# Values in natural layout, and the router's sums inside the last layer

### Which function is being tuned?

```python
x = x + conv_window_attention(_gn(x))            # 8 heads of 16 channels, windows of 64
t = _to_tokens(x)
# four layers; layers 1 and 3 work on rows rolled by 32 tokens
def helper(x, i):
    x = x + _swin(_ln(x, ln1g[i], ln1b[i]), ...) # 8 heads of 32 channels, windows of 64,
                                                 # scores = content + shifted relative logits
    h = _ln(x, ln2g[i], ln2b[i]) @ W1[i].T + b1[i]
    h = relu(_dwconv(h, Wdw[i], bdw[i]))
    return x + h @ W2[i].T + b2[i]
t = t + _L1_attn_ref(_ln_t(t), ...)
# experts, on u = _ln_t(t):
logits = mean(u, axis=tokens) @ Wr + br          # one choice of 2 of 8 experts per image
h = gelu(u @ W1[e] + b1[e]); y = h @ W2[e] + b2[e]
t = t + _layer_norm(sum_of_weighted_y + u, gamma, beta)
```

### What does the change do?

V is kept with the tokens of a tile on the partitions, one block of 33 columns per head, and without zeros. ScalarE evicts both tiles of a job in one instruction over 128 partitions. The windows of a block are assigned to the two halves of the partitions in another order, so that after the transpose the probabilities of a window lie on the same half as its rows of V; the value matmul has 64 rows and 33 columns, one per head and window. In the last layer each pass adds t to its result and stores the sum; the next pass takes the statistics, normalises, sums on TensorE and stores the normalised rows. The router's passes are gone but for the last pair's remainder, and the expert passes load both results. The last layer's rows stay rolled by 32, and the output stores undo it.

```diff
-        Vd = sb("Vd", [P, NW, HP, 2 * VC])
-        Vc = Vd[:, :, :, :].rearrange("p w a v -> p (w a v)")[:, 0:NW * HP * 2 * VCC]\
-            .rearrange("p (w a v) -> p w a v", w=NW, v=2 * VCC)
+        Vd = sb("Vd", [P, NT, H, VC])
+        Vc = Vd[:, :, :, :].rearrange("p n h v -> p (n h v)")[:, 0:NT * H * VCC]\
+            .rearrange("p (n h v) -> p n h v", n=NT, v=VCC)
+        spare = sb("spare", [P, 2, NT, C])
...
-        def set_v(eng, ops, v, d, n):
-
-            ops.memset(v[:, :, :, :], 0.0).then_inc(vd_set, 1)
-            eng.wait_ge(vd_set, n + 1)
-            for h2 in range(2):
-                last = ops.memset(v[WIN * h2:WIN * (h2 + 1), :, :, (d + 1) * h2 + d:(d + 1) * (h2 + 1)], 1.0)
-            last.then_inc(vd_set, 1)
-
-
-        def v_views(lt, k, w2, h2):
+        def set_v(ops, v, d):
+
+            ops.memset(v[:, :, :, d:d + 1], 1.0).then_inc(vd_set, 1)
+
+
+        def v_views(lt, k):
 
             v, d = (Vc, DC) if lt is None else (Vd, DH)
-            src = ps[k % 4][WIN * w2:WIN * (w2 + 1), 0:4 * HP * d].rearrange("p (j h a d) -> p j h a d", j=2, h=2, d=d)
-            return v[WIN * h2:WIN * (h2 + 1), 4 * k + w2:4 * k + 4:2, :, (d + 1) * h2:(d + 1) * h2 + d], src[:, :, h2]
-
-        def pe_start(pe, it, lt, job, k, after=False):
+            src = ps[k % 4][:, 0:2 * H * d].rearrange("p (n h d) -> p (n h) d", n=2, d=d)
+            return v[:, 2 * k:2 * k + 2, :, :].rearrange("p n h v -> p (n h) v")[:, :, 0:d], src
...
+        def segment(b, mw, g):
+            return 2 * TPB * b + TPB * g + mw
...
-            for j in range(TPB):
-                wp = b * TPB + j
-                src = relT[hp % 2][:, 2 * wp:2 * wp + 2, :].rearrange("p w t -> p (w t)")
-
-                dst = ps[1 + n % 3][:, j * P:(j + 1) * P].rearrange("p (h s) -> p s h", h=2)
-                nc.tensor.matmul(dst, src, ident[:], start=j == 0, stop=False, is_transpose=True, skip_group_check=True)
+            for mw in range(4):
+                w = 2 * (b * TPB + mw)
+                src = relT[hp % 2][:, w:w + 2, :].rearrange("p w t -> p (w t)")
+                dst = ps[1 + n % 3][:, :].rearrange("p (h x s) -> p x s h", h=2, s=WIN)[:, mw]
...
-            v, cols = (Vc, 2 * VCC) if lt is None else (Vd, 2 * VC)
+            apart(pe)
+            v, cols = (Vc, VCC) if lt is None else (Vd, VC)
             for j in range(TPB):
-                for w2 in range(2):
-                    w = 2 * (b * TPB + j) + w2
-                    last = nc.tensor.matmul(
-                        ps[6 + n % 2][WIN * w2:WIN * (w2 + 1), j * P:j * P + cols],
-                        PT[:, n % 2, j * P + WIN * w2:j * P + WIN * (w2 + 1)], v[:, w, hp, :],
-                        start=True, stop=True, skip_group_check=True)
+                for h in range(2):
+                    for w2 in range(2):
+                        r = slice(WIN * w2, WIN * (w2 + 1))
+                        a = (2 * h + j % 2) * P + WIN * (j // 2)
+                        last = nc.tensor.matmul(ps[6 + n % 2][r, j * P + h * cols:j * P + (h + 1) * cols],
+                                                PT[r, n % 2, a:a + WIN], v[r, b * TPB + j, 2 * hp + h, :],
+                                                start=True, stop=True, skip_group_check=True)
             last.then_inc(o_ready.sem, 1)
...
+                if n == USUM_AT and has_sum(p):
+                    pe.wait_ge(oT_taken.sem, oT_taken.of(it, lt, NB))
+                    pe_usum(pe, p - 1)
...
+        def pe_usum(pe, p):
+
+            pe.wait_ge(u_ready.sem, u_ready.at(p, NB))
+            for i in range(2):
+                for n in range(8):
+                    last = nc.tensor.matmul(ps[0][:, 2 * i:2 * i + 2], uu[:, 8 * i + n, :], ones[:, 0:2],
+                                            start=n == 0, stop=n == 7, skip_group_check=True)
+                last.then_inc(usum_ready.sem, 1)
...
-            with pe.Fori(0, pairs // 2) as j:
-                for q in range(2):
-                    b0 = j * 2 + q
-                    for i in range(2):
-                        pe.wait_ge(u_ready.sem, u_ready.at(b0, 2 * i + 2))
-                        for n in range(8):
-                            last = nc.tensor.matmul(ps[i][:, 0:2], un[q][:, 8 * i + n, :], ones[:, 0:2],
-                                                    start=n == 0, stop=n == 7)
-                        last.then_inc(usum_ready.sem, 1)
-                    pe.wait_ge(usum_taken.sem, usum_taken.at(b0, 2))
...
-                for h2 in range(2):
-                    dst, src = v_views(lt, k, 0, h2)
-                    last = nc.scalar.activation(dst, src, ACT.Copy)
-                last.then_inc(v_act.sem, 1)
+                dst, src = v_views(lt, k)
+                nc.scalar.activation(dst, src, ACT.Copy).then_inc(v_taken.sem, 1)
...
+        def dve_unorm(dve, p, b):
+            dve.wait_ge(m_rstd.sem, m_rstd.at(p, b + 1))
+            if b == 0:
+                dve.wait_ge(stored_u, p * 32 + 32)
+            for n in range(b * TPB, (b + 1) * TPB):
+                last = nc.vector.tensor_scalar(uu[:, n, :], tt[:, n, :], umv[:, n, 0:1], urstd[:, n:n + 1],
+                                               ALU.subtract, ALU.mult)
+            last.then_inc(u_ready.sem, 1)
...
-            if job == "V":
-                dve.wait_ge(v_ready.sem, v_ready.at(it, k + 1))
-                for h2 in range(2):
-                    dst, src = v_views(lt, k, 1, h2)
-                    last = nc.vector.tensor_copy(dst, src)
-                last.then_inc(v_dve.sem, 1)
...
+                if has_sum(p) and USTATS_AT <= n < USTATS_AT + NB:
+                    if n == USTATS_AT:
+                        dve.wait_ge(t2_ready.sem, t2_ready.at(p - 1, NB))
+                    dve_stats(dve, own, tt, n - USTATS_AT, m_stats, ustats, umv)
+                if has_sum(p) and UNORM_AT <= n < UNORM_AT + NB:
+                    dve_unorm(dve, p - 1, n - UNORM_AT)
...
+                if p is not None:
+                    if k == 0:
+                        dve.wait_ge(tt_in.sem, tt_in.at(p, 32))
+                    dve.wait_ge(xo_ready.sem, xo_ready.at(lt, k + 1))
+                    part = tt[:, k * TPB:(k + 1) * TPB, :].rearrange("p n c -> p (n c)")
+                    nc.vector.tensor_tensor(part, part, xb, ALU.add).then_inc(t2_ready.sem, 1)
...
-        def dve_u(dve, own, n, j, q):
-
-            dve.wait_ge(m_in[q].sem, m_in[q].at(j, 64))
-            own.made(nc.vector.tensor_tensor(t2[q], tm[q], xm[q][:, :, :], ALU.add))
-            own.wait()
-            for k in range(NB):
-                dve_stats(dve, own, t2[q], k, m_stats)
-            for k in range(NB):
-                dve_norm(dve, n, t2[q], un[q], k, m_rstd, u_ready)
...
-            if following:
-                dve_u(dve, own, pairs + b0 + 1, pairs // 2 + j + q, 1 - q)
-            dve.wait_ge(yo_free[q].sem, yo_free[q].at(j, 32))
+            dve.wait_ge(yo_free[q].sem, yo_free[q].at(j, 96))
...
-                for i in range(2):
-                    sp.dma_start(xm[q][:, i * 8:(i + 1) * 8, :], tile_rows(a_scr, b0 * (2 * ROWS) + i * ROWS))\
-                        .then_inc(m_in[q].sem, 16)
-                    sp.dma_start(tm[q][:, i * 8:(i + 1) * 8, :], tile_rows(t_scr, b0 * PTOK + i * TOK))\
-                        .then_inc(m_in[q].sem, 16)
+                for dst, src in ((un[q], u_scr), (t2[q], t2_scr)):
+                    for i in range(2):
+                        sp.dma_start(dst[:, i * 8:(i + 1) * 8, :], tile_rows(src, b0 * PTOK + i * TOK)).then_inc(m_in[q].sem, 16)
...
+                def last_pass(p, par):
+                    lt = p + (layers - 1) * pairs
+                    sp.wait_ge(xn_ready.sem, xn_ready.at(lt, NB))
+                    apart(sp)
+                    last = isinstance(p, int) and p == pairs - 1
+                    if not last:
+                        sp_load(sp, a_scr, (p + 1) * (2 * ROWS) + par * SHIFT, ROWS)
+                    if not has_sum(p):
+                        sp.wait_ge(stored_a, pairs * 32 + lt * 96)
+                    sp_load_xr(sp, a_scr, p * (2 * ROWS) + par * SHIFT, ROWS)
+                    if has_sum(p):
+                        sp.wait_ge(u_ready.sem, u_ready.at(p - 1, NB))
+                        apart(sp)
+                        store_pair(u_scr, p - 1, uu, stored_u)
+                        sp.wait_ge(stored_2, p * 32)
+                        apart(sp)
+                    for i in range(2):
+                        sp.dma_start(tt[:, i * 8:(i + 1) * 8, :], tile_rows(t_scr, p * (2 * TROWS) + i * TROWS + par * SHIFT))\
+                            .then_inc(tt_in.sem, 16)
+                    if last:
+                        sp.wait_ge(o_ready.sem, o_ready.at(lt + pairs, NSTEP))
+                        sp.wait_ge(stored_u, 64)
+                        load_moe(0, 0)
+                    sp.wait_ge(t2_ready.sem, t2_ready.at(p, NB))
+                    apart(sp)
```

(100 more changed lines are left out.)

201 lines of the change are left out of this document (112 added, 89 removed).

### Where does the old version spend its time?

The page is one execution under the profiler, slowest core; times in us unless marked ns, Lnnn a source line. Parts: engine busy times, 40 slices in busy tenths (PEclk is TensorE's granted clock), DMA queues, the critical chain, the costliest instruction groups (busy, mean ns, idle before and its releaser), DMA issues.

```text
span 5125.6 us, 171182 instructions
## 1 busy us (share of the span) xinstructions
PE 4526.3 (88%) x69572; PEld 3564.6 (70%) x69572; DVE 3809.7 (74%) x9225; ACT 2137.2 (42%) x3774; POOL 987.9 (19%) x1285
## 2 busy tenths in 40 slices
PE   7999789899988999898889999999899999996777
PEld 6777577777766777676667777777677777775555
DVE  7888777776777777776677777777777777777798
ACT  3333344444444444444444444444444444441232
POOL 3444111111111111111111111111111111103565
PEclk9999899998999999999999999999999999996788
DMA  2222211111111111111111111111111111114542
GB/s 63 65 65 69 57 44 44 44 44 44 44 50 47 44 44 44 44 44 44 50 47 44 44 44 44 44 44 50 47 44 44 44 44 44 44 36 108 133 110 70
DMA packets 401601, 271.86 MB, mean 53 GB/s; under 512 B 20125, under 2 KB 382869, under 8 KB 400885
## 3 DMA queue, kind: packets, MB, share of 16 engines
q1 hardware_dynamic: 380405, 194.26, 14.3%
q10 hardware_dynamic: 20480, 67.13, 5.6%
HBM read 133.40 MB, written 60.82 MB: 38 GB/s over the span
## 4 chain that ended last, share of the span: by engine, by line
PE 60%; DVE 15%; issue 11%; ACT 9%; DMA 2%; POOL 1%; ACTq 1%; SPq 1%; DVEq 0%; POOLq 0%
PE ps L535 12%; PE ps L587 7%; PE ps L612 7%; PE ps L599 6%; PE ps L571 5%; PE ps L485 5%; PE ps L517 4%; DVE Vd L1066 3%; ACT qf L828 3%; PE ps L551 3%; PE ps L459 2%; PE ps L430 2%; ACT kT L838 2%; PE ps L463 1%; PE ps L408 1%
## 5 line engine op out<-in xcount | busy, mean ns | idle before, releaser
L1108 DVE TENSOR_REDUCE mx<-ps 128x8 f32<-128x512 f32 x640 | 438.6, 685 | 548.5 <-PE ps L587 499.4
L535 PE MATMUL ps<-QA,RA 128*128 128x32 bf16 x8192 | 681.2, 178 | 77.2 <-ACT kT L838 28.5
L1369 POOL TENSOR_SCALAR rstd<-mv 128x4 f32<-128x4 f32 x384 | 99.3, 259 | 3357.4 <-DVE mv L1016 3335.5
L535 PEld LDWEIGHTS ps<-QA,RA 128*128 128x128 bf16 x8192 | 631.6, 97 | 118.9 <-issue 36.7
L896 ACT ACTIVATE PT<-ps 128x512 f32<-128x512 f32 x640 | 381.5, 596 | 777.2 <-PE ps L599 777.2
L535 PE MATMUL ps<-QA,RB 128*128 128x32 bf16 x8192 | 674.9, 178 | 12.8 <-issue 12.8
L535 PE MATMUL ps<-QC,RC 128*128 128x32 bf16 x8192 | 674.6, 178 | 1.5 <-issue 1.5
L535 PEld LDWEIGHTS ps<-QA,RB 128*128 128x128 bf16 x8192 | 634.2, 97 | 12.9 <-issue 11.6
L535 PEld LDWEIGHTS ps<-QC,RC 128*128 128x128 bf16 x8192 | 631.6, 97 | 2.6 <-issue 2.6
L1112 DVE TENSOR_TENSOR S<-ps,mx 128x512 f32<-128x512 f32 x640 | 442.5, 691 | 21.9
L612 PE MATMUL ps<-Vd,PT 128*64 128x66 f32 (+1 forms) x10240 | 445.4, 231 | 7.0 <-DVE osb L1125 2.7
(11 more groups left out here) (177 smaller groups left out, 9455.2 us busy)
## 6 DMA issues: line engine op xcount, KB each, us to landing
xs<-a_scr SPq DMA_DIRECT2D x80, 512.0 KB, 6.7
xr<-a_scr SPq DMA_DIRECT2D x80, 512.0 KB, 6.9
a_scr<-xr SPq DMA_DIRECT2D x64, 512.0 KB, 3.3
QC<-QA ACTq DMA_DIRECT2D x64, 256.0 KB, 3.7
QA<-QA ACTq DMA_DIRECT2D x64, 256.0 KB, 3.4
QC<-kE ACTq DMA_DIRECT2D x64, 256.0 KB, 3.6
QA<-kE ACTq DMA_DIRECT2D x64, 256.0 KB, 5.2
Vd<-t_scr SPq DMA_DIRECT2D x32, 512.0 KB, 6.9
```

What stands on the lines that cost most here:

```text
L535: last = nc.tensor.matmul(dst, r[:, hp, 2 * (WIN - 1 - t):2 * (2 * WIN - 1 - t)], q[:, hp // 2, hp % 2, t, :], start=i == 0, stop=i == 2, ...
L1108: own.made(nc.vector.tensor_reduce(mx[:, n % 2, :], bank, AX_X, ALU.max))
```

### What were the times without the change?

| | |
|---|---|
| median of 3 runs | 5128.93 us (5102.15 to 5129.75) |
| the profiled execution | 5127.41 us |
| its span | 5125.6 us, mean granted clock 0.93 |
| TensorE busy | 4526.3 us (88%) |
| VectorE busy | 3809.7 us (74%) |
| ScalarE busy | 2137.2 us (42%) |
| GpSimd busy | 987.9 us (19%) |
| chain that ended last | PE 60%, DVE 15%, issue 11%, ACT 9%, DMA 2% |

### What happened to the run time?

Slower: a run takes 1.6% more time than it did.

The kernel became slower: 5207.53 us median (5175.02 to 5222.76, four runs) against 5126.78 us, a ratio of 1.016 with a 95% interval of 1.010 to 1.022. The profiled execution took 5202.27 us.

What follows compares the result with a forecast made beforehand. It took TensorE to bound the layers (busy 831 of 900 us) and VectorE the expert stretch. Terms of -70 - 20 + 50 - 90 - 45 + 55 gave -120 us: 5005 us, between 4910 and 5100.

Steps and rivals of the forecast that it cites:

- Values, +50 us: Value matmuls in the layers: 16 smaller ones a step for 8, 348 ns becoming 400 or somewhat more; +50 us over 640 steps.
- The prediction's own worst case: Value matmuls: new ones keep 43 ns each, 696 ns for 348 a step, +220 us, kernel about 5180 us; slower given 0.09.
- V's evictions and VectorE's relief, -90 us: Evictions of V in the layers: TensorE's waits for VectorE's half mostly go, -70 us; VectorE's lost work perhaps -20 us more.
- the sum: Whole kernel, all terms added: -70 - 20 + 50 - 90 - 45 + 55 = -120 us.
- The tail, -135 us: Behind the last layer: router's stretch shrinks from 115 to some 25 us, -90; expert passes -6 a pair, -45 in all.
- The last layer, +55 us for the router's work: Last layer: seven passes with 12 to 15 us more VectorE and some 3 us more TensorE work, about +8 each, +55.

### Why was the prediction wrong?

It forecast 5005 us, 2.4% faster; the kernel took 5207.5 us, 1.6% slower. The main cause is the doubled number of value matmuls. Splitting each of them in two in the kernel before, with nothing else changed, cost 321 us (5123 to 5444 us); halving their number in the changed kernel, with the same output columns written, took away 336 us (5207.5 to 4872 us). Three kernels lead in steps from one to the other: +321 us for the doubled count, -171 for V's layout and evictions, -66 for the router's part. The steps add up because each starts where the last one ends, so their sum proves nothing; and the kernel between the last two steps, V's part with the old router, had times from 5253 to 5332 us, so that 171 and 66 can each be off by some tens of us.

- *Values, +50 us: the step that failed.* It took the new value matmul to cost what a score matmul costs, 25 ns, where the old one cost 43, both busy time over count; 8 old ones a step made 348 ns and 16 new ones 400. Two things are wrong in it. The smaller is the count: both prices are for one instruction of the trace, and a float32 matmul of the source is two of them. A step has 16 value instructions before (696 ns, which is 445.4 us over 640 steps) and 32 after, so that the term at its own prices is 32 x 25 = 800 ns for 696, some +70 us. The larger is the price: the 32 instructions are busy for 747.4 us in all, 36 ns each, +302 us. In the timeline they take 1.12 us from the first start to the last end, where 16 took 0.69 us. Halving the columns saved nothing (with 17 columns in the first attention or 33 in the layers: 1.11 and 1.12 us), nor did 32 rows for 64 (1.12 us). Scores are cheap by their order: issued head by head in place of the two heads in turn, they went from 0.69 to 0.97 us a step and the kernel took 190 us more. The values have no such turns. The prediction's own worst case, that the new matmuls keep the old price, came to +220 us, near the +302 us measured, but by luck: with both counts right it is 32 x 43 for 16 x 43 ns, some +445 us, and that did not happen either. Each of the 16 added instructions lengthened the step by 27 ns (0.43 us over 16). The Trainium skill has the warning, in "TensorEngine Tiling (Array Packing)", section Instruction Overhead: "Don't take tiling factor from a dimension that's already small", with about 60 cycles of overhead a matmul. The value matmuls here agree with the warning, at 29 ns from start to start on average whether 33 or 17 columns are streamed. Its figure does not fit the others: at the full clock, where 60 cycles of 2.4 GHz are 25 ns by estimate, score instructions start 15 ns apart on average, and sums with 128 columns of weights and 2 streamed 112 ns. The Trainium skill's "TensorE: Matmul & The Clock Gate", section Why this matters for your kernels, has a matmul of 32 rows take as long as one of 128, with the gain in concurrent tiles; the unchanged 1.12 us at 32 rows in place of 64 agrees.
- *V's evictions and VectorE's relief, -90 us: right in kind, priced at about half.* The forecast was that one ScalarE eviction over all partitions ends TensorE's waits for VectorE's half. At the same number of matmuls the new layout with one ScalarE eviction was 171 us faster (5444 to 5273 us), and giving VectorE its half back cost the changed kernel 212 us. TensorE's waits for V, 86 us, fell to 4 us. A wait that the sum left out went with them, that for K around the same evictions: 21 us before, none in the changed kernel, and 55 us with VectorE sharing again.
- *The tail, -135 us: held.* This was the end of the router's passes (-90) and shorter expert passes (-45). All behind the last layer went from 460.9 to 338.5 us, -122. An expert pair takes 36 us in place of 40, by the chain below; the sum had said 34. At every second pair stands a new wait of TensorE, for the experts' weights, 34.7 us in all.
- *The last layer, +55 us for the router's work: over-priced as far as can be seen, and yet the stage is 95 us longer.* With the router's part undone the last layer still took 1054.0 us, and with it 1065.7, for 970.8 before; the 12 us between the two are less than the 31 us by which layer 1 differed between the same two kernels. VectorE's 112 normalisations of 341 ns came on top of 690 us of work in 1054, and TensorE's sums took 29.1 us of busy time. The rest of the 95 us comes with the V part, and some of it with the clock: in this stage it was 0.90, with or without the router's work, for 0.95 before. With V's part alone, four of the stage's eight passes began with 14 us of which TensorE was busy for 9.0 to 10.2, and then had 27 us at the half clock.
- *The clock was not in the sum.* TensorE was busier (92% for 88%) and its granted clock lower, 0.95 for 0.98 in the first attention. Layer 1 ran in 1107.9 us at 0.92 in the changed kernel and in 1076.5 us at 0.95 in the one with V alone, with the same code. The cost of the doubled count is hardly a matter of the clock: with the value matmuls split and nothing else changed, their busy time grew by 290 us (445.4 to 735.8) of the 307 us by which the profiled execution grew, at a mean granted clock of 0.927 for 0.930. Why TensorE idled at the start of the last layer's passes, ahead of the half clock, stays open.

The chain behind the last layer in the changed kernel: start, length, what.

```profile
4975.29 3.20 DMA QC<-in_moe_b
4978.62 15.87 PE ps L752 x32
4994.49 14.30 PE ps L763 x128
5013.45 1.93 DVE work L1290 x4
...
5047.17 3.07 DMA QC<-in_moe_b
5050.37 15.84 PE ps L752 x32
```

From 4978.62 to 5050.37 us two pairs pass, 35.9 us each, and each such stretch begins behind a load of expert weights that TensorE waited for.

### What carries over to other kernels?

Price small matmuls by the length of their group from first start to last end in the timeline, not by busy time over count and not by columns times rows: here, at the full clock and with 64 columns of weights, 16 instructions took 0.66 to 0.69 us with 34 to 66 columns streamed and 64 to 128 rows, and 32 took 1.11 to 1.15 us with 17 to 33 columns streamed and 32 to 128 rows. Take the group from a kernel that issues it in the same order and with the same columns of weights: 32 took 0.69 us with two heads in turn, and 3.73 us with 128 columns of weights. Count price and number in the same unit, instructions of the trace or matmuls of the source. A layout that removes zeros but doubles the number of matmuls lost here, on a TensorE that is the bound, although no product with a zero was left in it. Where two heads or tiles can be issued in turn, keep the turns; and where one engine can evict all partitions in nearly the time it takes for half of them, a second engine's share can cost more in waits than it relieves (212 us here).

### What was unexpected of the hardware?

The order of identical float32 matmuls was worth 190 us: 32 score instructions of 32 rows and 64 columns took 0.69 us with two heads in turn and 0.97 us head by head. Of the 190 us, 171 are in the busy time of these instructions (413.2 to 584.2 us), part of them at a lower clock.

Streaming fewer columns or using fewer rows made a small float32 matmul no cheaper: 29 to 31 ns from start to start with 64 columns of weights. The router's sums, with 128 columns of weights and only 2 streamed, took 112 ns.

A ScalarE eviction of 64 partitions and 512 elements took 588 ns, one of 128 partitions 604 ns; two of 64 partitions and 256 elements took 378 ns each.

The mean granted clock fell in some stages where TensorE had more to do or took longer over it: from 0.98 to 0.95 in the first attention of the changed kernel, and from 0.93, 0.95 and 0.94 to 0.89, 0.90 and 0.91 in the first three layers with the scores reordered. It is no rule: with each value matmul of the kernel before split in two, the layers had 0.93, 0.95, 0.93 and 0.96, where the unsplit ones had 0.93, 0.95, 0.94 and 0.95. With half the rows of the value matmuls left out it was 0.890 over the whole execution, the lowest of all, and what set it is open.
